# Who tags the list batches, and when the second chunk is gathered, in a decoder layer with routed experts

## What was changed

VectorE tags all eight batches, and ScalarE none. The routing block gathers only the first chunk; the second is gathered at the start of the experts' block, ahead of the third. The running numbers that the choices need (iota8) are loaded in the logits block; VectorE's wait for the other constants, and the two casts that need them, stand behind the choices. TensorE's first small product of the search waits for the first tries.

```diff
@@ logits_block, sync
-            sp.wait_ge(zeroed, 32)
+            sp.dma_start(iota8[:], iota8_dram).then_inc(zeroed, 16)
+            sp.wait_ge(zeroed, 48)
@@ route_block, scalar
-            for b in range(Q // BATCH):
-                part, kth = divmod(b, 2)
-                if b not in ACT_TAGS:
-                    continue
-                act.wait_ge(rows_hit, b + 1)
-                for k in range(BATCH):
-                    t = part * BATCH + k
-                    ins = nc.scalar.activation(tagged[:, b % RING, :, k], hit_row[:, b % RING, :, k], ACT.Copy, scale=tag[:, t:t + 1])
-                ins.then_inc(tags_made, 1)
@@ route_block, tensor
             pe.wait_ge(cleared, 1)
+            pe.wait_ge(tried, 1)
             for i in range(STEPS):
...
-                if b in ACT_TAGS:
-                    pe.wait_ge(tags_made, ACT_TAGS.index(b) + 1)
-                else:
-                    pe.wait_ge(dve_tags, DVE_TAGS.index(b) + 1)
+                pe.wait_ge(dve_tags, b + 1)
@@ route_block, vector
-            dve.wait_ge(const_in, 160)
-            v.tensor_copy(limits_h[:], limits[:])
-            v.tensor_copy(same_h[:], same[:])
-
             link(v.tensor_reduce(gates[:, 0, :], pr[:], AX, ALU.max))
...
             ins.then_inc(routed, 1)
+            dve.wait_ge(const_in, 144)
+            v.tensor_copy(limits_h[:], limits[:])
+            v.tensor_copy(same_h[:], same[:])
             dve.wait_ge(pe_done, 1)
...
-                if b in DVE_TAGS:
-                    dve.wait_ge(rows_hit, b + 1)
-                    v.tensor_tensor(tagged[:, at], hit_row[:, at],
-                                    tag_h[:, part * BATCH:(part + 1) * BATCH].unsqueeze(1).to_broadcast([P, ROWS, BATCH]),
-                                    ALU.mult).then_inc(dve_tags, 1)
+                dve.wait_ge(rows_hit, b + 1)
+                v.tensor_tensor(tagged[:, at], hit_row[:, at],
+                                tag_h[:, part * BATCH:(part + 1) * BATCH].unsqueeze(1).to_broadcast([P, ROWS, BATCH]),
+                                ALU.mult).then_inc(dve_tags, 1)
@@ chunks gathered in the routing block
-ROUTED = 2
+ROUTED = 1
```

More of the change, by code:

```diff
@@ L850, in inputs_of_logits, with logits_block @@
     return inputs
-def logits_block(nc, tiles, rows_dram, sum_dram, inputs, logits):
+def logits_block(nc, tiles, rows_dram, sum_dram, inputs, logits, iota8, iota8_dram):
     groups = tiles // NB
@@ L973, in _, with route_block @@
             take(groups - 1)
-def route_block(nc, tiles, cap, logits, rows_dram, ids, sh, consts):
+def route_block(nc, tiles, cap, logits, iota8, rows_dram, ids, sh, consts):
     LT = -(-cap // P)
@@ L985, in route_block @@
     _, parts, starts, widths, tiles_of = chunks_of(cap)
-    ACT_TAGS = (0, 2, 4)
-    DVE_TAGS = (1, 3, 5, 6, 7)
     RING = 4
@@ L1012, in route_block @@
         ebase = sb("ebase", [P, 1])
-        iota8 = sb("iota8", [P, E])
         gt = sb("gt", [P, F])
@@ L1073, in route_block @@
         rows_hit = sem("rows_hit")
-        tags_made = sem("tags_made")
         dve_tags = sem("dve_tags")
@@ L1082, in _ @@
         def _(sp):
-            for dst, name in ((ident, "ident"), (same, "same_expert"), (before, "before"), (ebase, "ebase"), (iota8, "iota8"),
+            for dst, name in ((ident, "ident"), (same, "same_expert"), (before, "before"), (ebase, "ebase"),
                               (iota_row, "iota_row"), (tag, "tag"), (part_base, "part_base"), (dummy, "dummy_row"), (limits, "limits")):
@@ L1101, in _ @@
             nc.scalar.activation(pr[:, :, :], pr[:, :, :], ACT.Exp).then_inc(act_done, 1)
-            act.wait_ge(const_in, 160)
+            act.wait_ge(const_in, 144)
             nc.scalar.activation(warm[:, 1:2], dummy[:], ACT.Sign)
@@ L1131, in _ @@
         def _(pe):
-            pe.wait_ge(const_in, 160)
+            pe.wait_ge(const_in, 144)
             pe.wait_ge(routed, 2)
@@ L1935, in decoder_layer @@
         logits = c.enter_context(nc.sbuf_tensor("logits", [P, tokens // P, E], FP32))
+        iota8 = c.enter_context(nc.sbuf_tensor("iota8", [P, E], FP32))
         with ExitStack() as near:
@@ L1940, in decoder_layer, with moe @@
                              {k: ins["xattn_" + k] for k in ("wq", "wk", "wv", "wo", "bq", "bk", "bv", "bo")}, ins, inputs)
-            logits_block(nc, tokens // P, rows, total, inputs, logits)
-        moe(nc, tokens, cap, ins, rows, total, out, logits)
-def moe(nc, tokens, cap, ins, rows, total, out, logits):
+            logits_block(nc, tokens // P, rows, total, inputs, logits, iota8, ins["iota8"])
+        moe(nc, tokens, cap, ins, rows, total, out, logits, iota8)
+def moe(nc, tokens, cap, ins, rows, total, out, logits, iota8):
     tiles = tokens // P
@@ L1949, in moe @@
         sh = shared_by_route_and_experts(nc, c, cap)
-        route_block(nc, tiles, cap, logits, rows, ids, sh, ins)
+        route_block(nc, tiles, cap, logits, iota8, rows, ids, sh, ins)
         experts_block(nc, tiles, cap, rows, ids, sh, total, out, {k: ins[k] for k in ("w1", "w2", "b1", "b2")}, ins)
```

## The program it belongs to

```python
probs = softmax(x @ Wr + br)
gates, ids = top_k(probs, 2)
order = lexsort((-gates.reshape(-1), ids.reshape(-1)))   # by expert, largest gate first
...
valid = rank < cap                                       # cap = ceil(1.2 * N / 8) = 1229
disp_tok = zeros(E * cap + 1, int32).at[pos].set(s_tok)  # the list of tokens of each expert
xg = x[disp_tok].reshape(E, cap, D)
h = silu(einsum('ecd,edh->ech', xg, W1) + b1)
out = einsum('ech,ehd->ecd', h, W2) + b2
y = zeros((N, D)).at[disp_tok].add(out * gate)
```

## Where the time went without the edit

| what | value |
|---|---|
| median of 3 runs | 1590.31 us |
| the profiled execution's own time | 1590.29 us |
| its span in the trace | 1588.6 us |
| routing block, first to last instruction of an engine | 964.29 to 1076.49 us |
| first product of the experts' block | 1079.07 us |
| TensorE's granted clock, 1022 to 1079 us | 0.50 |
| TensorE's granted clock, 1086 to 1120 us | 1.00 |

### One profiled run, no edit

The page is one execution under the profiler, slowest core; times in us unless marked ns, Lnnn a source line. Parts: engine busy times, 40 slices in busy tenths (PEclk is TensorE's granted clock), DMA queues, the critical chain, the costliest instruction groups (busy, mean ns, idle before and its releaser), DMA issues. The chain is left out here.

```text
span 1588.6 us, 43802 instructions
## 1 busy us (share of the span) xinstructions
PE 1422.3 (90%) x17886; PEld 1197.1 (75%) x17886; DVE 1017.0 (64%) x2263; ACT 1008.8 (64%) x1504; POOL 619.9 (39%) x688
## 2 busy tenths in 40 slices
PE   8999999999999999999999772158999999999990
PEld 5777777777777777777777551048999999999980
DVE  5666666666677777777777647874454454454582
ACT  5677777767777776777777554246565565565563
POOL 2645444454542313222232100013455455455386
PEclk9999999999999999999999986558999999999995
DMA  6012222121122222222221173003443443443464
GB/s 194 28 56 62 62 62 62 49 64 54 61 62 68 82 69 74 75 82 82 82 81 42 55 219 86 0 8 103 97 104 48 99 102 50 99 103 50 95 241 180
DMA packets 115142, 130.72 MB, mean 82 GB/s; under 512 B 26650, under 2 KB 97084, under 8 KB 114944
## 3 DMA queue, kind: packets, MB, share of 16 engines
q1 hardware_dynamic: 100288, 106.18, 21.7%
q0 software_dynamic: 14656, 21.74, 7.8%
HBM read 83.73 MB, written 44.16 MB: 81 GB/s over the span
## 5 line engine op out<-in xcount | busy, mean ns | idle before, releaser
L527 ACT ACTIVATE at_pr<-at_A 128x2048 f32<-128x2048 f32 x128 | 240.8, 1881 | 147.0 <-PE at_A L347 147.0
L622 DVE TENSOR_REDUCE at_mx<-at_A 128x12 f32<-128x1536 f32 x128 | 224.6, 1755 | 55.8 <-PE at_A L312 52.2
L767 POOL TENSOR_SCALAR_AFFINE_SELECT at_pr<-at_pr 128x2048 f32<-128x2048 f32 x64 | 128.7, 2010 | 204.8 <-ACT at_pr L527 204.7
L1855 POOL DMA_INDIRECT total<-ex_o,ids x70 | 116.0, 1656 | 187.7 <-DVE ex_o L1783 172.8
L1724 DVE TENSOR_TENSOR ex_hT<-ex_h,ex_hT 128x384 fp32r<-128x384 f32 (+1 forms) x192 | 113.0, 588 | 95.8 <-ACT ex_hT L1657 95.5
L658 DVE TENSOR_TENSOR at_oT<-at_C,at_oT 128x512 fp32r<-128x512 f32 x64 | 44.3, 692 | 165.0 <-ACT at_oT L540 165.0
L347 PE MATMUL at_A<-at_qp,at_kt 32*128 32x256 f32 x2048 | 139.7, 388 | 0.0
L362 PE MATMUL at_C<-at_pr,at_v 128*32 128x128 f32 x4096 | 138.3, 276 | 1.0 <-ACT at_oq L534 1.0
L362 PEld LDWEIGHTS at_C<-at_pr,at_v 128*32 128x32 f32 x4096 | 104.0, 109 | 43.3 <-issue 42.1
L1656 ACT ACTIVATE ex_h<-ex_U,ex_b 128x384 f32<-128x384 f32 (+1 forms) x192 | 116.1, 605 | 29.8 <-PE ex_U L35 24.8
L774 POOL TENSOR_SCALAR at_shift<-at_mv 128x2 f32<-128x2 f32 x64 | 14.8, 230 | 265.0 <-DVE at_mv L686 262.4
(11 more groups left out here) (246 smaller groups left out, 3072.2 us busy)
## 6 DMA issues: line engine op xcount, KB each, us to landing
ex_w_in<-in_w SPq DMA_DIRECT2D x16, 1024.0 KB, 6.5
at_turned<-in_x_turned SPq DMA_DIRECT2D x16, 512.0 KB, 4.6
at_x<-in_x SPq DMA_DIRECT2D x16, 512.0 KB, 4.1
x<-at_y SPq DMA_DIRECT2D x32, 256.0 KB, 2.4
at_x<-x SPq DMA_DIRECT2D x16, 512.0 KB, 4.0
at_turned<-in_ctx_turned SPq DMA_DIRECT2D x16, 512.0 KB, 4.9
rows<-at_y SPq DMA_DIRECT2D x32, 256.0 KB, 2.3
total<-at_y SPq DMA_DIRECT2D x32, 256.0 KB, 3.0
```

The source lines that it names most:

```text
L527: nc.scalar.activation(pr[:, k % 2].rearrange("p i n a q -> p (i n a q)"), A[:].rearrange("p i n a q -> p (i n a q)"), ACT.Exp).then_inc(e ...
L622: nc.vector.tensor_reduce(mx[:, k % 2, 0:12], A[:, 0:3].rearrange("p i n a k -> p (i n a) k"), AX, ALU.max).then_inc(max_done, 1)
L767: nc.gpsimd.affine_select(out=t, in_=t, compare_op=ALU.is_ge, fill=0.0, base=0, pattern=[[0, 16], [1, P]], channel_multiplier=-1).then_inc ...
L1855: nc.gpsimd.indirect_dma_start(sum_dram, bass.IndirectOffsetOnAxis(ap=ids[0:n, e, at:at + 1], axis=0), o[0:n, pr, b, :], None, bounds_chec ...
```

## Measured

Change in run time: -0.3%.

The kernel after takes 1587.15 us (median of 10 runs, 1585.01 to 1588.61), the kernel before 1591.61 us in the same comparison (10 runs, 1590.01 to 1593.09). The ratio is 0.997, with a 95% interval of 0.996 to 0.998: faster by about 4.5 us, where the forecast was 6.8 us. The forecast of 1583.5 us counted from 1590.31 us, and the kernel before took 1.3 us more in this comparison; so of the 3.65 us by which the forecast is too low, 1.3 come from the starting point and 2.3 from the change. The profiled executions have spans of 1588.6 us before and 1585.4 us after.

A forecast was written before the change was run, and what follows sets the result against it. Between the logits and the first expert the engines work in one chain with nothing beside it, so savings come off the end: 1590.31 - 2.1 (choices) - 4.7 (lists) = 1583.5 us, moved gathers counted as nothing; range 1581.2 to 1586.4.

The forecast's parts named there:

- The choices: Routing's start: VectorE's 1.90 us wait for the last constant and two casts leave the path to the choices; about 2.1 us less.
- The lists: List stage: VectorE tags every batch at 2.61 us and becomes the limit, TensorE no longer awaits ScalarE's tags; about 4.7 us less.
- The end of the routing block: Between GpSimd's last routing gather and the next block's first: an earlier end gives at most some tenths, counted as nothing.
- The moved gathers: Experts' block start: second chunk's three gathers land at about 1085.1, before TensorE turns that chunk at 1085.97; no cost counted.
- The feared way to a slower end: Experts' block: seven gathers at 2.40 us instead of 1.01, TensorE waits some 9 us, about 1592 us; slower given 0.02.

## Afterwards

### Why the prediction was too low

The main cause of the measured outcome: three parts of the routing work got shorter by 9.1 us together, and 5.1 us of that were lost again at the start of the experts' block. There GpSimd now sends thirteen gathers in a row instead of ten, and while the end of that row runs, TensorE's signals of finished products reach ScalarE up to 5.6 us late, where they came within 0.02 us before. With the six gathers that the second expert needs held back, and nothing else altered, the way from the block's first product to its first down-projection fell from 26.16 to 20.79 us and the kernel took 1581.67 us, 0.64% below its kernel before, where the change as made is 0.3% below. With three gathers whose rows nobody reads added to the kernel before, the way grew from 21.09 to 24.60 us, with the same late signals, and the kernel became 0.23% slower.

Point by point:

- The choices: forecast 2.1 us less, because VectorE no longer waits for the constants and the casts move into a wait. Measured 2.06 us. Right.
- The lists: forecast 4.7 us less, with VectorE as the limit at 2.61 us a batch and TensorE's product at 2.49 us. Measured 4.60 us, at the same 2.61. Right.
- The end of the routing block: forecast a few tenths at most, counted as nothing. Measured 2.43 us. The forecast took the recorded end of the last gather for the end of GpSimd's part; the new block began 2.45 us after it, and with the second chunk gathered in the routing block again the 2.4 us came back. The Trainium skill, in "Perfetto Trace Analysis", section "DMA Instruction — SWDGE (GPSIMD)", says that the recorded end of such an instruction is the end of the generation of its descriptors and not of the movement of data. The trace agrees: the first chunk's last gather ended at 1066.15, and the wait for its data at 1068.01.
- The moved gathers, the step that failed: the second chunk's gathers, moved to the start of the experts' block, were forecast to land in time, at about 1085 against TensorE's need at 1086. In the trace after the second chunk is turned without a wait, and the third after one of 0.36 us. The arithmetic was right, and the step was wrong all the same: it asked only whether the data come in time, and priced the gathers at nothing otherwise. Measured 5.07 us: 3.5 of TensorE waiting for ScalarE, which was itself waiting for TensorE's late signals, and about 1.6 in 24 matmuls behind that wait that took 6.04 us instead of 4.48, at a mean granted clock of 0.72 to 0.80 where it was 1.00 before the idle time.
- The feared way to a slower end, gathers of 2.40 us each and TensorE waiting some 9 us for them, did not come: all thirteen took 1.01 to 1.32 us.

The terms come to -2.1 - 4.6 - 2.4 + 5.1 = -4.0 us; the timed difference is 4.5 us. The two misses have opposite signs and cancel in part, which was luck: the moved gathers are 5.1 us off, the change as a whole 2.3. The third part of the change, the moving of the gathers, counted as nothing, is in fact a loss of 2.6 us in the traces; with it undone the kernel took 1584.84 us, against 1587.15 with it, though the intervals of the two ratios touch.

My first theory of the loss, that ScalarE waited for its own instructions behind the load of the second expert's weights, was wrong as well. With ScalarE's 48 instructions of the list stage put back, as idle ones, the way stayed at 26.67 us, and with the weights' load moved behind the stretch it stayed at 26.7 us. Neither the place of ScalarE's instruction load nor the weights make it. The Trainium skill, in "Runtime: NRT & Kernel Launch", section "Instruction fetch mechanics", says that crossing a page of instructions is mostly hidden; that agrees with the first of these runs.

What stays open: by which path the gathers hold up TensorE's signals, and how long a row may be. Ten gathers in a row cost nothing in the kernel before, and 1.2 us when the rest of the change stood around them. The signals that ScalarE and VectorE gave in the same stretch and that the trace holds came within 0.02 us. The Trainium skill, in "DMA: Bandwidth & Descriptors", section "SWDGE vs HWDGE vs iDMA", says that GpSimd writes the descriptors of its DMAs into rings in SBUF; no run here shows whether that has a part in it.

### What to carry to other kernels

When transfers are moved, check more than whether their data land in time: look at what else runs while they are sent, and send at a busy stage's start only what this stage needs; holding back six gathers that had 20 us to spare took the kernel from 0.3% to 0.64% below the kernel before. When an engine waits for another whose rows say that it was done long ago, suspect the signal and not the work: compare the time at which the semaphore rose with the end of the work, and test it by taking away what runs beside it. Don't take the recorded end of GpSimd's last DMA for the end of its block; here the next block began 2.45 us later.

### What the runs showed of the hardware that was not expected

- During a long row of indirect gathers by GpSimd, the semaphores that TensorE raises rose late, for its products by 1.6 us at first and by 5.6 us at most, one rise every 1.5 to 2.2 us; 1.2 us after the last gather the four still outstanding rose within 0.22 us, from 1090.28 to 1090.50. TensorE's own matmuls ran at their usual pace meanwhile, 24 in 4.48 us.
- ScalarE's signals to VectorE stayed prompt in that stretch: VectorE began at 1084.16, when ScalarE's activation ended at 1084.13.
- The routing block with gathers by GpSimd at its end ended 2.45 us after the last recorded one; with the gathers long done it ended 0.35 us after VectorE's last instruction.
- An idle time of 3.53 us of TensorE cost about 1.6 us more by the granted clock behind it. In the kernel before with extra gathers TensorE waited 3.56 us at the same place and the next 24 matmuls took 4.51 us at a granted clock of 1.00, so that second loss doesn't come each time.
